# Two pairs of PSUM banks in turn for the early score maxima, and the second chunk's query splits spread over three steps

### Which function is being tuned?

```python
# first layer, feed-forward: two of eight experts by gate, and a shared one
h = einsum('td,ehd->teh', x_flat, experts_w1)
expert_out = einsum('teh,edh->ted', silu(h), experts_w2)
x = x + shared + einsum('ted,te->td', expert_out, gates)

# second layer, attention (16 heads of width 8); convq, convk: 3 taps over tokens
Q = linear(concat([q_in, conv1d(q_in, convq)]), qproj)
K = linear(concat([k_in, conv1d(k_in, convk)]), kproj)
V = linear(x, Wv_w, Wv_b)
tau   = sigmoid(tau2(gelu(tau1(x))))
delta = sigmoid(del2(gelu(del1(x))))
scores = Q @ K.T / sqrt(8) * tau[..., None] + delta[:, :, None, :]
attn = softmax(scores)            # its row maxima are what the "maxima" units find
out = linear(attn @ V, out_w, out_b)
```

### Which lines change?

Units 7, 9, ... 19 write banks 1 and 2 instead of 6 and 7, and their maxima are read from there. Before its first use of these banks a unit waits until the second chunk's gate and values and the third chunk's delta gate have been read out of them. Units 7 to 20 wait for the maximum of the unit two before, not one before. The third chunk's query convolution, which writes banks 0 and 1, waits until the first 20 maxima are taken. VectorE's split of the second chunk's queries gives way after its first cast and after its second: it is done in three steps, with a maximum after each, where it was one. The other chunks' splits stay in one go.

```diff
@@ -268,6 +268,8 @@
 BETWEEN = len(EARLY_STEPS)
 EARLY = BETWEEN + 2
 
+SECOND_PAIR = range(7, BETWEEN, 2)
+
 AHEAD = 8
 
 LAST_FIRST = 32 - EARLY
@@ -277,6 +279,11 @@
 def early_unit(u):
 
     return u // 2 % 4, u % 2, u // 8
+
+
+def early_pair(u):
+
+    return 1 if u in SECOND_PAIR else 6
 
 
 def first_unit(u):
@@ -1031,6 +1038,7 @@
                 if stage == "conv":
                     w.wait_ge(S("gate_t"), 2)
                     w.wait_ge(S("v"), 8)
+                    w.wait_ge(S("f_free"), BETWEEN)
                     conv(2, "convq", 1, 0, "mm_convq")
                     early(BETWEEN + 1)
                     w.wait_ge(S("gated"), 36)
@@ -1118,10 +1126,14 @@
                 landed(*range(c + 1))
                 w.wait_ge(S("p_dl"), 8)
                 w.wait_ge(S("conv_k"), 1)
-                w.wait_ge(S("f_free"), u)
+                if u in SECOND_PAIR:
+                    w.wait_ge(S("gate_t"), 2)
+                    w.wait_ge(S("v"), 8)
+                    w.wait_ge(S("gate_d"), 3)
+                w.wait_ge(S("f_free"), u - 1 if SECOND_PAIR[0] <= u <= SECOND_PAIR[-1] + 1 else u)
                 lo, hi = RANGE[c]
                 for hh in range(2):
-                    t = e.matmul(bank(6 + hh)[:, 0:hi - lo], query(hh, 0, pair, b),
+                    t = e.matmul(bank(early_pair(u) + hh)[:, 0:hi - lo], query(hh, 0, pair, b),
                                  KS[64 * hh:64 * hh + 51, pair, lo:hi], start=True, stop=True)
                 t.then_inc(S("f_full"), 1)
 
@@ -1912,12 +1924,18 @@
 
             def parts_of(src, outs, n, done, before):
 
+                drain(parts_apart(src, outs, n, done, before))
+
+            def parts_apart(src, outs, n, done, before):
+
                 out_ = [outs[:, k, 0:n] for k in range(3)]
                 e.tensor_copy(out_[0], src).then_inc(done, 1)
+                yield
                 w.wait_ge(done, before + 1)
                 e.tensor_tensor(src, src, out_[0], ALU.subtract).then_inc(done, 1)
                 w.wait_ge(done, before + 2)
                 e.tensor_copy(out_[1], src).then_inc(done, 1)
+                yield
                 w.wait_ge(done, before + 3)
                 e.tensor_tensor(src, src, out_[1], ALU.subtract).then_inc(done, 1)
                 w.wait_ge(done, before + 4)
@@ -1958,9 +1976,12 @@
                 yield from idle(2)
                 values(c)
                 yield from idle(3)
-                query_parts(c)
-                yield
-                yield
+                if c == 1:
+                    yield from query_parts(c)
+                else:
+                    drain(query_parts(c))
+                    yield
+                    yield
 
             def keys(stage):
                 if stage == "taps":
@@ -2003,13 +2024,13 @@
                                        in1=tauC[:, 0:n], op0=ALU.mult, op1=ALU.mult).then_inc(S("q_tau"), 1)
                 w.wait_ge(S("q_tau"), c + 1)
                 w.wait_ge(S("d_sq"), 48 * c)
-                parts_of(C3[0][:, 0:n], qp, n, S("q_parts"), 5 * c)
+                yield from parts_apart(C3[0][:, 0:n], qp, n, S("q_parts"), 5 * c)
 
             def early(u):
                 b, pair, c = early_unit(u)
                 lo, hi = RANGE[c]
                 w.wait_ge(S("f_full"), u + 1)
-                e.tensor_reduce(mx4[:, 0, :, pair, b, c:c + 1], PS[:, 6:8, 0:hi - lo], AX.X,
+                e.tensor_reduce(mx4[:, 0, :, pair, b, c:c + 1], PS[:, early_pair(u):early_pair(u) + 2, 0:hi - lo], AX.X,
                                 ALU.max).then_inc(S("f_free"), 1)
 
             def first(u, m):
```

### What does the profiler show before the change?

One profiled execution on the slowest core, in us unless ns is written; L12 is line 12 of the kernel. 1 busy time (PEld: TensorE's weight loads), 2 busy tenths in 40 slices (PEclk: granted clock), 3 DMA queues, 4 the chain that ended last, 5 costly groups with the idle time before them and its releaser, 6 DMA issues.

```text
span 1434.9 us, 22831 instructions
## 1 busy us (share of the span) xinstructions
PE 1258.8 (88%) x8436; PEld 496.8 (35%) x8436; DVE 1219.2 (85%) x1534; ACT 1030.0 (72%) x1826; POOL 678.1 (47%) x777
## 2 busy tenths in 40 slices
PE   4755789889976996889799999999999999999996
PEld 2211334333443443333322222222222222223796
DVE  6899889988989875466899999999999999982664
ACT  5641688678846844642379998999899998998664
POOL 4999859967978875524342003000020003440374
PEclk8855889999988998999989999999999999999998
DMA  8422222222322312350232116100010000002024
GB/s 237 105 81 88 65 77 87 83 61 89 95 67 61 109 45 60 81 94 31 48 90 54 31 32 86 24 2 3 2 24 3 2 2 2 19 30 59 21 78 119
DMA packets 83609, 84.15 MB, mean 59 GB/s; under 512 B 15529, under 2 KB 59050, under 8 KB 83498
## 3 DMA queue, kind: packets, MB, share of 16 engines
q1 hardware_dynamic: 80356, 77.21, 20.9%
q0 software_dynamic: 2496, 5.13, 1.1%
q10 hardware_dynamic: 646, 0.36, 0.1%
HBM read 66.45 MB, written 16.23 MB: 58 GB/s over the span
## 4 chain that ended last, share of the span: by engine, by line
PE 52%; DVE 22%; ACT 10%; POOL 8%; issue 7%; DMA 1%; POOLq 0%; DVEq 0%; ACTq 0%
DVE mx L2035 14%; PE PS L1207 14%; PE PS L1195 8%; PE PS L888 6%; PE PS L897 6%; PE PS L1159 5%; PE PS L1277 3%; PE PS L1292 3%; PE PS L840 3%; POOL D L2267 2%; ACT D L1406 2%; ACT L1406 1%; POOL D L2286 1%; ACT HB L1433 1%; PE PS L806 1%
## 5 line engine op out<-in xcount | busy, mean ns | idle before, releaser
L1593 ACT ACTIVATE aa<-PS 128x512 f32<-128x512 f32 x1024 | 552.0, 598 | 53.8 <-PE PS L1195 43.4
L2035 DVE TENSOR_REDUCE mx<-PS 128x2 f32<-128x1024 f32 x480 | 551.7, 1216 | 8.5 <-PE PS L1159 6.4
L1207 PE MATMUL PS<-aa,D 128*32 128x256 f32 x4096 | 321.2, 391 | 1.5 <-ACT aa L1593 0.6
L1195 PE MATMUL PS<-D 54*128 54x512 bf16 x1024 | 214.0, 389 | 8.7 <-ACT aa L1593 8.5
L1159 PE MATMUL PS<-D 51*128 51x512 bf16 x960 | 191.5, 383 | 9.5 <-DVE mx L2035 8.4
L2404 POOL CAST n<-nm 16x128 bf16<-16x128 f32 x15 | 4.2, 282 | 354.9 <-ACT nm L1575 354.9
L897 PE MATMUL PS<-xnT,f_w 128*128 128x512 f32 x288 | 159.1, 646 | 7.6 <-ACT HB L1433 6.8
L1433 ACT ACTIVATE HB<-PS 128x512 f32<-128x512 f32 x144 | 83.9, 595 | 107.1 <-PE PS L897 99.8
L1207 PEld LDWEIGHTS PS<-aa,D 128*32 128x32 f32 x4096 | 84.3, 108 | 194.5 <-issue 152.5
L888 PE MATMUL PS<-HB,f_w 128*128 128x512 f32 x288 | 145.2, 613 | 6.8 <-DVE GO L1860 5.9
L840 PE MATMUL PS<-D,ident 128*128 128x512 f32 x192 | 108.7, 692 | 29.1 <-POOL D L2274 24.2
(11 more groups left out here) (439 smaller groups left out, 1707.4 us busy)
## 6 DMA issues: line engine op xcount, KB each, us to landing
D<-bc SPq DMA_DIRECT2D x128, 256.0 KB, 3.6
GB<-gd SPq DMA_DIRECT2D x32, 256.0 KB, 4.4
D<-sq SPq DMA_DIRECT2D x8, 384.0 KB, 5.7
xs<-zero SPq DMA_DIRECT2D x1, 2944.0 KB, 22.0
f_w<-in_L_ffn_experts_w SPq DMA_DIRECT2D x1, 2048.0 KB, 9.1
f_w<-in_L_ffn_experts_w SPq DMA_DIRECT2D x8, 256.0 KB, 4.5
aa<-in_L_ffn_W SPq DMA_DIRECT2D x8, 256.0 KB, 3.2
D<-in_L_ffn_W SPq DMA_DIRECT2D x8, 256.0 KB, 3.6
```

The source lines that it names most:

```text
L1195: e.matmul(take_exp(s + hh), KS[64 * hh:64 * hh + 54, p, 128 * kb:128 * kb + 128], QP[64 * hh:64 * hh + 54, qc % 2, p, :], start=True, sto ...
L1207: t = e.matmul(PS[32 * j:32 * j + 32, 7, cs], va[:, kb, 9 * h:9 * h + 32], Pt[K % 3][:, 512 * j + 256 * n:512 * j + 256 * n + 256], start= ...
L1593: e.activation(Pt[K % 3][:, c:c + 512], bank((s + hh) % 3), ACT.Exp).then_inc(S("e_free"), 1)
L2035: e.tensor_reduce(mx4[:, G % 2, :, pair, b, c:c + 1], max_banks(m), AX.X, ALU.max).then_inc(freed(m)[0], 1)
```

### How fast was the old version?

| | us |
|---|---|
| median of 3 runs | 1437.58 |
| lowest, highest | 1436.34, 1438.44 |
| the profiled execution | 1436.64 |
| its span in the trace | 1434.9 |
| TensorE busy | 1258.8 (88%) |
| VectorE busy | 1219.2 (85%) |
| ScalarE busy | 1030.0 (72%) |
| GpSimd busy | 678.1 (47%) |
| mean granted TensorE clock | 0.934 |

### What did the forecast say?

TensorE's waits for VectorE's maxima bound the stretch, then VectorE's list up to unit 11, then TensorE alone; 4.2 us won at unit 11 and two waits of 0.27 make 4.7, forecast 1433.0 us, range 1430.8 to 1435.6.

### Faster or slower?

Change in run time: -0.27%.

With the change the kernel takes 1434.87 us (median of 20 runs, 1433.09 to 1436.46) against 1438.63 us before (20 runs, 1435.2 to 1444.2). The ratio is 0.9973, with a 95% interval of 0.9964 to 0.9981, that is, between 2.7 and 5.2 us faster; the medians are 3.76 us apart. The profiled execution took 1434.74 us, its span is 1433.0.

A forecast was written before the change was run, and what follows sets the result against it.

The forecast's parts named there:

- Unit 7 can start when TensorE is done with its down products: End of last feed-forward chunk's weave: unit 7, needing only unit 5's maximum and ScalarE's sigmoids, starts at 641.3, without its 2.64 us wait.
- VectorE's list to unit 9's maximum keeps its lengths and closes only its 0.58 us pause, and unit 11 comes 4.2 us earlier by it: VectorE from unit 6: no work removed, unit 9's maximum ends at 651.4; unit 11 starts about 651.5 instead of 655.65.
- Behind unit 11 TensorE alone is the limit, and two more waits of 0.27 us go: TensorE behind unit 11: the waits before units 13 and 17 go too, bringing the gain from 4.2 to 4.7 us.
- The late query store may cost some tenths by holding up the delta loads: Query store issued some 3 us later pushes back delta loads, needed near 662 us; holding TensorE at unit 16 could give 1441 us.
- The rest only shifts: The ffn's tail and the attention follow in series and should only shift; no size of their own.

### Why was the prediction right, and the term that was off?

Some words first. An early unit is a pair of score matmuls on TensorE into a pair of PSUM banks, and the maximum that VectorE takes of them. The split is VectorE's work of 3.4 us that turns the second chunk's queries into three bfloat16 parts. The stretch runs from the start of unit 6's maximum to unit 20's matmuls.

The prediction was 1433.0 us, 4.6 under the 1437.58 of three runs of before, and faster by over 0.2%. Over 20 runs each, before took 1438.63 us and the changed kernel 1434.87, a ratio of 0.9973 (0.9964 to 0.9981): right in its direction and within its range (1430.8 to 1435.6), with a gain of 3.76 us between the medians where 4.6 was forecast.

**The main cause.** The kernel is faster because TensorE works one unit ahead of VectorE's maxima and no longer stands still for them for long. In the traces the stretch went from 34.93 us to 30.67. The waits before early units were 2.64, 0.82 and three of about 0.27 us, in sum 4.3; after the change they are 0.49, 0.65 and 0.52, in sum 1.7. The matmuls from unit 7 to the down products behind it took 3.83 us before (643.95 to 647.78), with the first of them at half clock, and 2.30 after (642.08 to 644.38). In TensorE's own time 2.6 us of waits and 1.5 of low clock make 4.1 of the 4.26. The low clock by itself held up nothing before: TensorE was done at 647.78 and still waited 0.82 us for unit 7's maximum, which VectorE, busy with the split, took only from 647.24 on. VectorE did not get faster either: from the start of unit 6's maximum to the end of unit 9's it needed 9.29 us before and 9.32 after.

**Both parts are needed.** With the second pair of banks alone the stretch took 34.13 us and the kernel's ratio was 1.0 (0.9989 to 1.0011): the unbroken split still stood before unit 7's maximum, so the long wait came back as 3.03 us before unit 9, and the low clock behind it. With the splits spread and no second pair the stretch took 34.60 us, ratio 0.9994 (0.9982 to 1.0007): unit 7 waited its 2.64 us as ever, and the matmuls at half clock behind it then made VectorE wait 0.93 us. Each part alone leaves one long wait with the low clock behind it; alone they win 0.80 and 0.33 us in the stretch, together 4.26.

Step by step:

- *Unit 7 can start when TensorE is done with its down products.* Held: it starts at 642.08, right behind them, with no wait.
- *VectorE's list to unit 9's maximum keeps its lengths and closes only its 0.58 us pause, and unit 11 comes 4.2 us earlier by it.* That VectorE's order sets units 9 and 11 is shown: with the pieces of the split two steps later both waits vanished. The size missed. From the start of unit 6's maximum, unit 11 came after 655.65 - 642.69 = 12.96 us before and 652.90 - 643.52 = 9.38 after, so 3.6 us were won. The pause did close, but the list got no shorter. The term taken at its old length was the last cast of the split: 0.43 us before, 1.38 after, since GpSimd's addition now runs beside it. With that addition held until the split was done the cast took 0.43 again, unit 11 waited no more and came after 8.79 us, and the stretch took 30.08 us: 0.59 us of the gain had gone there. The forecast of 651.5 for unit 11 was 8.81 us on the same count.
- *Behind unit 11 TensorE alone is the limit, and two more waits of 0.27 us go.* Held, and the two waits were worth a little more: unit 11 to unit 19 took 18.57 us before (655.65 to 674.22) and 17.89 after (652.90 to 670.79), 0.34 for each.
- *The late query store may cost some tenths by holding up the delta loads.* It did not: counted from unit 6's maximum the loads were issued 3.6 us later (6.29 and 9.84 us after its start; "some 3" was forecast for the store ahead of them), and unit 16 started at 664.08 with no wait.
- *The rest only shifts.* Up to the attention, yes: the lead of the changed kernel's trace was 3.43 us at unit 20, 3.6 at the first product of the attention (722.9 against 726.5), though the granted clock from 700 to 720 us was 0.50 where it was 0.80, and 3.06 at an attention group near 1261. In the profiled pair 1.5 of it went in one stretch at a granted clock of 0.57 (1262 to 1266 us), where the kernel before had 1.00. Four other kernels of this study, which differ only around the early units, spent 757.3 to 758.1 us behind unit 20, before 757.3, this one 758.8. Why the clock fell there is open; that the kernel is faster rests on the medians of 20 runs.

The size, then: 4.7 us were forecast for the stretch, 4.2 up to unit 11 and 0.5 behind it; measured were 4.26, 3.58 and 0.68.

### What carries over to other kernels?

A second buffer removes a wait only if the consumer's order lets its result come before the next use. Here a block of 3.4 us of other work on VectorE (the split of the queries) stood between two maxima, and the second buffer alone moved the wait two units on and won 0.80 us in the stretch; with short pieces and a maximum after each it was 4.26. When pieces are moved to new places, list what the neighbouring engine does at that moment: durations read at the old place need not hold at the new one.

### What did the runs show of the hardware?

**VectorE and GpSimd hold each other up.** In the changed kernel VectorE's subtraction (two inputs in SBUF) ran from 649.62 to 650.30, GpSimd's addition started at 649.79 and took 1.64 us instead of 1.26, to 651.43, and VectorE's cast started at 650.34 and ended at 651.72, 0.29 us behind the addition: 1.38 us instead of 0.43. With the addition moved behind the cast both had their old lengths. The maxima, which read PSUM, did not lengthen beside GpSimd's work: three in 3.47 us. The Trainium skill, in "SBUF — State Buffer", section "SBUF: two separate sides", describes the port pair that the two engines share as "an exclusive lock, not a bandwidth split"; the trace agrees in the main: the addition started with 0.51 us of the subtraction left and is longer by 0.38, and the cast ends only when the addition has.

**Behind a TensorE wait of about 3 us the next matmuls ran at half clock.** Waits of 2.64 us (before, and with the spreading alone) and 3.03 us (banks alone) ended in stretches of 10 us with a granted clock of 0.83, that is, a part of them at 1.2 instead of 2.4 GHz, and two up products took 2.07 or 2.08 us instead of 1.12; in the next 10 us it was 1.00 again. In the changed kernel and the two built on it with a piece of work moved, where no wait before an early unit was longer than 0.66 us, it stayed at 1.00 from 640 to 670 us. The low clock made TensorE's work 1.5 us longer in the kernel before, where VectorE was later still, so that by the timelines it cost no time, and 1.7 us longer with the banks alone, where the next unit came that much later. The Trainium skill, in "TensorE: Matmul & The Clock Gate", section "What's actually happening", says that the throttled clock is the default and that activity lifts it; the three kernels with a long wait agree. The low stretch near 1262 us in the changed kernel does not show such a cause: TensorE was busy 11.07 of the 12 us ahead of it, and its waits of 0.59 and 0.24 us stand at the same place in the kernel before, at full clock.
